# A graph layer in float32: two of four tiles of a unit multiplied in three float32r parts

## The edit

In pairs 1 to 7 (`0 < m < PAIRS`), the first ten of the sixteen units of each block are handled in another way. Of their four tiles, two are split: ScalarE writes a float32r copy of the turned `adj` tiles (`high`), GpSimd writes the rest, turned minus copy, as float32r over the turned data (`a_low`), and TensorE runs three float32r matmuls for such a tile, in place of one float32 matmul. The matching tiles of `L` are split once, at the end of pair 0. The other two tiles of the unit, and all tiles of the last six units, stay float32. The buffers for this take the room of two slots: six are left of eight. Some pieces of the row-wise work move by one or two units.

```diff
@@ -33,13 +34,23 @@
 PART = ALL_TILES // PARTS
 PART_UNITS = PERIOD // PARTS
 X_PARTS = 8
-IN_SLOTS = 8
+IN_SLOTS = 6
+SPLIT_STEPS = 5
+SPLIT_TILES = 2
+HIGH_SLOTS = 5
+HIGH_AHEAD = 3
+HIGH_L_AT = 23
+EVEN_STEPS = tuple(range(STEPS))
+ODD_STEPS = tuple(range(STEPS))
 X_SLOTS = (IN_SLOTS - 2, IN_SLOTS)
 JUNK_SLOT = IN_SLOTS - 3
 QUADS_OF_SP = (0, 1)
 QUADS_OF_ACT = (2, 3)
 X_OF_BOTH = 2
-FILLED_BY_SP = 4
+FILLED_BY_SP = 2
 FILL_AT = 14
 DMA = 16
 TURNED_EARLY = 4
...
@@ -48,8 +59,8 @@
 PAIR_PE = dict(project=1)
-PAIR_ACT = dict(lift=0, v_tanh=4, log=7, tanh=10, store=20)
-PAIR_DVE = dict(sums=7, y=9, squares=10, log_argument=11, m_norm=13, coefs=15, residual=17, variance=18, shift=19)
+PAIR_ACT = dict(lift=0, v_tanh=6, log=9, tanh=12, store=20)
+PAIR_DVE = dict(sums=7, y=10, squares=11, log_argument=12, m_norm=14, coefs=16, residual=18, variance=19, shift=20)
 EVEN_PE, EVEN_ACT, LOAD_X = 17, 16, 21
 LAST_ACT = dict(v_tanh=21, log=23, tanh=25, store=31)
 LAST_DVE = dict(sums=22, y=23, squares=24, log_argument=25, m_norm=27, coefs=28, residual=29, variance=30, shift=31)
...
@@ -93,12 +104,17 @@
         def next_place():
             return (nc.sbuf_base + 31) // 32 * 32
-        a_in = []
+        a_in, a_low = [], []
         for i in range(IN_SLOTS):
             if i == X_SLOTS[0]:
                 x_all = over("x_all", [P, ALL_TILES, D], F32, next_place())
+            a_low.append(over(f"a_low_{i}", [P, GROUPS, STEP_COLS], F32R, next_place()))
             a_in.append(sb(f"a_in_{i}", [P, GROUPS, STEP_COLS]))
+        a_high = sb("a_high", [P, HIGH_SLOTS, SPLIT_TILES, ROWS], F32R)
+        L_at = next_place()
         L = sb("L", [P, ALL_TILES, D])
+        L_low = over("L_low", [P, ALL_TILES, D], F32R, L_at)
+        L_high = sb("L_high", [P, 2 * SPLIT_STEPS * SPLIT_TILES, D], F32R)
         y = sb("y", [P, ALL_TILES, D])
         rows_at = next_place()
         sb("rows_place", [P, PARTS * Numbers.KINDS * PART])
...
@@ -165,7 +183,15 @@
             if m == 0:
                 step = n // 2
                 return step % 2, 2 * (step // 2) + n % 2
-            return divmod(n, PERIOD)
+            j, i = divmod(n, PERIOD)
+            return j, 2 * (ODD_STEPS if j else EVEN_STEPS)[i // 2] + i % 2
+        def is_split(u):
+            m, n = divmod(u, PAIR_UNITS)
+            return 0 < m < PAIRS and unit_at(m, n)[1] < 2 * SPLIT_STEPS
+        SPLITS = [u for u in range(PAIRS * PAIR_UNITS) if is_split(u)]
         def step_at(m, s):
             j, w = unit_at(m, 2 * s)
...
@@ -175,8 +201,15 @@
             return PAIR_UNITS - 2 if b == 0 else PERIOD * (b + 1)
-        def place(n):
-            return n // 2 % IN_SLOTS, UNIT_COLS * (n % 2)
+        def place(m, n):
+            return (PAIR_STEPS * m + n // 2) % IN_SLOTS, UNIT_COLS * (n % 2)
+        def split_of(w):
+            return (slice(UNIT_TILES * w, UNIT_TILES * w + SPLIT_TILES), slice(SPLIT_TILES * w, SPLIT_TILES * (w + 1)))
+        def columns_of(at):
+            return slice(at, at + SPLIT_TILES * R)
         CHAINS = [(2 * f, 2) for f in range(PAIRS - 1)] + [(BLOCKS - 2, 1), (BLOCKS - 1, 1)]
...
@@ -339,6 +372,12 @@
                                                   scalar=c_b[:, t % PART:t % PART + 1], in1=L[:, t, :],
                                                   op0=ALU.mult, op1=ALU.add)
                 last.then_inc(L_made, 1)
+            def low_L(w):
+                tiles, high = split_of(w)
+                dve.wait_ge(L_high_made, w + 1)
+                v.tensor_tensor(L_low[:, tiles, :], L[:, tiles, :], L_high[:, high, :].bitcast(F32), ALU.subtract)\
+                    .then_inc(L_low_made, 1)
             L_step = steps_of(dve, L_s["dve_step"], [0])
...
@@ -501,25 +540,41 @@
                 first.append((TURNED_EARLY + i - 4, lambda i=i: L_rows(i)))
             for i in range(PART_UNITS):
                 first.append((LATE_ROWS + i, lambda i=i: L_rows(PART_UNITS + i)))
+            first += [(PAIR_UNITS - 1, lambda w=w: low_L(w)) for w in range(2 * SPLIT_STEPS)]
             schedule(blocks, first, lambda m: [], chain, PAIR_DVE, LAST_DVE)
         @block.scalar
         def _(act):
             a = nc.scalar
-            def refills(m, n):
-                if n % 2 == 0:
-                    s = n // 2 - 1 + IN_SLOTS
-                    pair, s = m + s // PAIR_STEPS, s % PAIR_STEPS
-                    if pair < PAIRS and (pair, s) >= (0, IN_SLOTS):
-                        act.wait_ge(unit_multiplied, PAIR_UNITS * pair + 2 * (s - IN_SLOTS) + 2)
-                        load_adj(act, pair, s, QUADS_OF_ACT)
+            def refills(u):
+                g = u // 2 - 1 + IN_SLOTS
+                if u % 2 == 0 and IN_SLOTS <= g < PAIRS * PAIR_STEPS:
+                    act.wait_ge(unit_multiplied, u)
+                    load_adj(act, *divmod(g, PAIR_STEPS), QUADS_OF_ACT)
+            def high(u):
+                h = SPLITS.index(u)
+                slot, at = place(*divmod(u, PAIR_UNITS))
+                act.wait_ge(unit_turned, u + 1)
+                wait(act, split_multiplied, h - HIGH_SLOTS + 1)
+                a.activation(a_high[:, h % HIGH_SLOTS, :, :].rearrange("p i (g r) -> p g i r", r=R),
+                             a_in[slot][:, :, columns_of(at)].rearrange("p g (i r) -> p g i r", r=R), ACT.Copy)\
+                    .then_inc(high_made, 1)
             def blocks(m, hooks):
                 for n in range(PAIR_UNITS):
-                    refills(m, n)
+                    u = PAIR_UNITS * m + n
+                    refills(u)
                     run(hooks, n)
+                    if u + HIGH_AHEAD in SPLITS:
+                        high(u + HIGH_AHEAD)
+            def high_L(w):
+                tiles, high = split_of(w)
+                act.wait_ge(unit_multiplied, 4 * (w // 2) + w % 2 + 3)
+                a.activation(L_high[:, high, :], L[:, tiles, :], ACT.Copy).then_inc(L_high_made, 1)
             def lift_x(g):
                 act.wait_ge(x_turned, g + 1)
...
@@ -647,6 +702,7 @@
             load_adj(act, 0, X_SLOTS[0] + 1, QUADS_OF_ACT)
             first = list(zip((0, 2, 4), late))
             first += [(6 + w // 2, lambda w=w: scale_L(PART_UNITS + w)) for w in range(PART_UNITS)]
+            first += [(HIGH_L_AT + w // 2, lambda w=w: high_L(w)) for w in range(2 * SPLIT_STEPS)]
             schedule(blocks, first, front, chain, PAIR_ACT, LAST_ACT, lambda: lift_block(BLOCKS - 1))
             act.wait_ge(stored, QUADS * DMA * len(CHAINS))
...
@@ -663,6 +719,14 @@
                     pool.wait_ge(x_in[g // (PERIOD // X_PARTS)], PAIRS // X_PARTS * QUADS * DMA)
                 g_e.tensor_tensor(y[:, tiles, :], x_all[:, tiles, :], x_all[:, tiles, :], ALU.mult)\
                     .then_inc(x_squared, 1)
+            for h, u in enumerate(SPLITS):
+                slot, at = place(*divmod(u, PAIR_UNITS))
+                columns = columns_of(at)
+                turned = a_in[slot][:, :, columns].rearrange("p g (i r) -> p g i r", r=R)
+                rest = a_low[slot][:, :, columns].rearrange("p g (i r) -> p g i r", r=R)
+                rounded = a_high[:, h % HIGH_SLOTS, :, :].rearrange("p i (g r) -> p g i r", r=R)
+                pool.wait_ge(high_made, h + 1)
+                g_e.tensor_tensor(rest, turned, rounded.bitcast(F32), ALU.subtract).then_inc(low_made, 1)
         @block.tensor
         def _(pe):
...
@@ -671,18 +735,34 @@
             def blocks(m, hooks):
                 for n in range(PAIR_UNITS):
                     j, w = unit_at(m, n)
-                    b = 2 * m + j
-                    slot, at = place(n)
-                    if w == 0:
+                    b, u = 2 * m + j, PAIR_UNITS * m + n
+                    slot, at = place(m, n)
+                    begins = w == 0 if m == 0 else n % PERIOD == 0
+                    ends = w == PERIOD - 1 if m == 0 else n % PERIOD == PERIOD - 1
+                    if begins:
                         wait(pe, block_copied, b - 1)
                     if m == 0 and j == 0:
                         pe.wait_ge(L_made, w + 1)
-                    pe.wait_ge(unit_turned, PAIR_UNITS * m + n + 1)
+                    pe.wait_ge(unit_turned, u + 1)
                     bank = acc[j].rearrange("p (g r) -> p g r", r=R)
-                    for i in range(UNIT_TILES):
+                    whole = range(UNIT_TILES)
+                    if u in SPLITS:
+                        h = SPLITS.index(u)
+                        pe.wait_ge(L_low_made, w + 1)
+                        pe.wait_ge(low_made, h + 1)
+                        for i in range(SPLIT_TILES):
+                            rounded = a_high[:, h % HIGH_SLOTS, i, :]
+                            rest = a_low[slot][:, :, at + R * i:at + R * (i + 1)]
+                            tile, high = UNIT_TILES * w + i, SPLIT_TILES * w + i
+                            t_e.matmul(acc[j], L_high[:, high, :], rounded, start=begins and i == 0, stop=False)
```

(12 more changed lines are left out.)

## The computation

```python
h = h_mul(x, embed)                      # exp_map_zero(log_map_zero(x) @ embed)
h = h_add(h, embed_bias[None, :])
neigh = exp_map_zero(adj @ log_map_zero(h))       # L = log_map_zero(h)
out = h_mul(jnp.concatenate((x, neigh), axis=1), layer)
out = h_add(out, layer_bias[None, :])
result = _layernorm(x + out, axis=-1)
```

## The kernel as it stood

| | before |
|---|---|
| time, median of 3 (us) | 1006.95 (1006.94 to 1008.06) |
| profiled execution (us) | 1006.71 |
| its span (us) | 1004.9 |
| granted TensorE clock, mean | 0.981 |
| TensorE busy | 950.4 us (95%) |
| VectorE busy | 829.7 us (83%) |
| ScalarE busy | 136.1 us (14%) |
| GpSimd busy | 16.8 us (2%) |
| moved by DMA | 281.89 MB, mean 281 GB/s |

### Its profile

How to read it: one execution, slowest core, us unless ns; L and a number is a source line. 1 busy time by engine, 2 the same in 40 slices (tenths; PEclk the granted TensorE clock), 3 DMA queues, 4 the chain that set the end, 5 groups by cost and what they waited for, 6 DMA issues and landing times.

```text
span 1004.9 us, 7956 instructions
## 1 busy us (share of the span) xinstructions
PE 950.4 (95%) x2624; PEld 457.0 (45%) x2624; DVE 829.7 (83%) x1531; ACT 136.1 (14%) x314; POOL 16.8 (2%) x22
## 2 busy tenths in 40 slices
PE   6949999999999999999999999999999999999980
PEld 6813444544444444444444444444444444444440
DVE  4799999499948999399948999399947999399966
ACT  5941300110100010010100010010100010011111
POOL 5000000000000000000000000000000000000000
PEclk9979999999999999999999999999999999999995
DMA  9999999999999999999999999999999999999100
GB/s 206 212 276 337 319 332 313 310 282 321 276 334 308 301 316 301 329 271 314 290 338 316 278 309 300 330 269 321 279 339 323 279 316 298 329 271 323 32 11 11
DMA packets 297273, 281.89 MB, mean 281 GB/s; under 512 B 9872, under 2 KB 297232, under 8 KB 297232
## 3 DMA queue, kind: packets, MB, share of 16 engines
q1 hardware_dynamic: 147008, 142.10, 52.7%
q10 hardware_dynamic: 150224, 139.28, 49.9%
HBM read 277.15 MB, written 4.19 MB: 280 GB/s over the span
## 4 chain that ended last, share of the span: by engine, by line
PE 90%; DVE 8%; ACT 1%; issue 1%; DMA 1%; ACTq 0%; DVEq 0%
PE psum L683 85%; DVE a_in L255 2%; PE psum L728 2%; PE psum L707 1%; PE psum L715 1%; DVE L L338 1%; PE psum L729 1%; PE psum L696 1%; DMA x_all<-x 1%; DVE L_numbers L329 0%; DVE L_numbers L272 0%; DVE L_numbers L270 0%; DVE L_numbers L271 0%; ACT y L603 0%; DVE block_numbers L272 0%
## 5 line engine op out<-in xcount | busy, mean ns | idle before, releaser
L683 PE MATMUL psum<-a_in,L 128*128 128x512 f32 x2048 | 885.3, 594 | 16.4 <-DVE L L338 14.4
L683 PEld LDWEIGHTS psum<-a_in,L 128*128 128x128 f32 x2048 | 388.5, 190 | 500.5 <-issue 475.8
L255 DVE STREAM_TRANSPOSE a_in<-a_in 128x2048 f32<-128x2048 f32 x256 | 573.1, 2285 | 12.5 <-DMA a_in<-adj 10.3
L393 DVE COPY v_numbers<-psum 128x8 f32<-128x8 f32 (+1 forms) x9 | 1.5, 161 | 107.8 <-PE psum L729 107.8
L576 ACT ACTIVATE lifted<-psum 128x512 f32<-128x512 f32 x16 | 9.6, 597 | 440.8 <-issue 431.4
L603 ACT ACTIVATE y<-y,v_numbers 128x128 f32<-128x128 f32 x64 | 25.6, 481 | 116.2 <-PE psum L683 71.9
L728 PE MATMUL psum<-w_v,lifted 128*128 128x129 f32 x128 | 27.7, 306 | 1.2 <-ACT lifted L577 1.2
L728 PEld LDWEIGHTS psum<-w_v,lifted 128*128 128x128 f32 x128 | 20.6, 191 | 9.2 <-issue 6.7
L551 ACT ACT_TABLE_LOAD x12 | 15.4, 1283 | 50.1 <-PE psum L683 38.5
L567 ACT ACTIVATE L<-L,L_numbers 128x128 f32<-128x128 f32 x64 | 18.9, 386 | 11.7 <-DVE L_numbers L376 11.7
L555 ACT ACT_TABLE_LOAD x11 | 14.1, 1283 | 45.5 <-PE psum L683 45.5
(11 more groups left out here) (183 smaller groups left out, 307.7 us busy)
## 6 DMA issues: line engine op xcount, KB each, us to landing
a_in<-adj SPq DMA_DIRECT2D x264, 512.0 KB, 10.0
a_in<-adj ACTq DMA_DIRECT2D x248, 512.0 KB, 12.0
x_rows<-x ACTq DMA_DIRECT2D x32, 128.0 KB, 9.1
x_all<-x SPq DMA_DIRECT2D x28, 128.0 KB, 5.8
out<-y ACTq DMA_DIRECT2D x28, 128.0 KB, 5.5
x_all<-x ACTq DMA_DIRECT2D x4, 128.0 KB, 6.5
out<-y ACTq DMA_DIRECT2D x8, 64.0 KB, 1.8
w_embed<-embed ACTq DMA_DIRECT2D x1, 64.0 KB, 2.7
```

What stands on the lines that cost most here:

```text
L255: v.transpose(unit, unit).then_inc(unit_turned, 1)
L683: last = t_e.matmul(bank, L[:, UNIT_TILES * w + i, :], a_in[slot][:, :, at + R * i:at + R * (i + 1)], start=w == 0 and i == 0, stop=w == P ...
```

## Measured

Run time went up by 7.1%.

| | before | after |
|---|---|---|
| time, median (us) | 1006.95 | 1079.26 (1076.05 to 1080.76) |
| ratio to before | | 1.071 (95%: 1.0693 to 1.0727) |
| span of the profiled execution (us) | 1004.9 | 1078.9 |
| granted TensorE clock, mean | 0.981 | 0.950 |
| TensorE busy | 950.4 | 942.7 |

The account below looks back on a forecast made before the run. TensorE was taken to set the pace; 280 split tiles saving 0.216 us each, 60.5 us in all, would give 946.5 us, and 7 to 8 us of new waits make 954, between 944 and 978.

Parts of the forecast that it names:

- The kernel before runs at TensorE's pace, 0.864 us a tile, and 280 tiles are split.: In pairs 1 to 7, TensorE without gaps sets the pace; 7 pairs x 20 units x 2 tiles are split.
- A split tile saves 0.216 us, since a float32r matmul costs a quarter of a float32 tile: 60.5 us in all.: On TensorE, three float32r matmuls at an assumed 0.216 us take 0.648 in place of 0.864; all saving on the path.
- The rival that it costs 0.432 us: On TensorE, a split tile takes 1.296 us, adding 121 us: 1128 us; slower by over 0.2% had chance 0.06.
- TensorE's new waits are 7 to 8 us in all.: TensorE's waits behind late data and transposes cost about 1 us a pair, raising 946.5 to 954 us.
- GpSimd fits, with 2.1 us in a split unit of 3.0 us.: In split units, GpSimd's work alone fits, estimated from twice the size of its 1.042 us operation.
- VectorE's bunched row work: Behind a pair's start, VectorE loses lead; its 93.9 us of work are 88% of the new pair.
- DMA or VectorE, slowed beside a busy GpSimd, could become the pace, with 983 us.: Milder miss: at 310 GB/s a pair's 34.6 MB take 111.6 us, 3.4 less than before; no chance of its own.

## Review

### Why the prediction was wrong

The forecast was 954 us, between 944 and 978. Measured were 1079.3, on the other side of the 1007 of the kernel before.

- **The kernel before runs at TensorE's pace, 0.864 us a tile, and 280 tiles are split.** Right: TensorE was idle for 2.0 of 910.4 us, and the trace after has 280 split tiles.
- **A split tile saves 0.216 us, since a float32r matmul costs a quarter of a float32 tile: 60.5 us in all.** Mis-sized, in the right direction: the quarter was assumed, and a float32r matmul took 0.235 us from start to start, a split tile 0.705, so 280 of them save 45 us. The rival that it costs 0.432 us did not come in.
- **TensorE's new waits are 7 to 8 us in all.** This step failed and turned the sign. TensorE was idle for 80.9 us of its stretch in place of 2.0, and some 38 us more went into matmuls at the lower clock behind the gaps (mean granted clock 0.96 in place of 1.00; its busy time fell by 7 us in place of 45): 79 + 38 - 45 = 72 us slower.
- **GpSimd fits, with 2.1 us in a split unit of 3.0 us.** Its size was near (2.37 us), but what was asked was throughput; what mattered is what its reads do to VectorE, and the latency. The prediction named VectorE's bunched row work, and ScalarE and GpSimd behind it, and put almost no price on them. VectorE's lead over TensorE, from the end of a unit's transpose to its first matmul, was already down to 8 us at its lowest before the change; with six slots and no split it was 4. Copy (1.06 us) and rest (2.37 us) with their signals need 3.6 us of it.
- **DMA or VectorE, slowed beside a busy GpSimd, could become the pace, with 983 us.** For VectorE this came in, and it is the nearest that the prediction came to the cause: VectorE was busy for 113 us more, of which only 4 us are new work (the split of `L`). But the price was taken from the DMA rate and was the wrong one: DMA moved 282 GB/s in a stretch of 115 us after, less than the 310 of before, and SyncE's queue waited 820.5 us for TensorE to free slots (718.4 before).

**The main cause.** A split unit now passes through VectorE's transpose, ScalarE's copy and GpSimd's rest before TensorE can multiply it, and in units 17 to 24 of each pair, where VectorE has little lead, these stages are slower than TensorE. With all copies and rests made and waited for, but every tile multiplied in float32, the kernel took 1096.5 us (one run) beside 1009.7; the faster matmuls gave back some 17 of their 45 us. What sets the pace there is VectorE, whose row-wise work is held while GpSimd reads: 71.9 of TensorE's 80.9 us of idle time lie before units whose copy began as soon as they were turned, and VectorE took 23.2 us for three of these units in place of 16.0. Just behind it lies a second limit, ScalarE's queue, which shows once the first is gone. The parts, each by a kernel that lacks it:

- Six slots and the moved schedule without any split: a ratio to the kernel before of 1.0064, about 6.5 us.
- GpSimd's reads, which hold VectorE: with memsets of about the same length in their place VectorE's busy time fell from 943 to 854 us, and TensorE's waits for units just turned from 71.9 to 22.0 us. But the ratio fell only from 1.071 to 1.0573, 14 us, since the waits for copies that ScalarE made late rose from 6.3 to 48.7 us.
- The length of GpSimd's step: with a rest of one sixteenth (0.32 us in place of 2.37) the ratio was 1.0234, 34 us less again; the waits for units just turned fell to 4.5 us, those for late copies to 42.7.
- What is left: six slots without a split cost 6.5 us and the matmuls save 45, so the kernel with that short rest should have run at about 968 us (1007 + 6.5 - 45), and took 1034. TensorE's gap there, 5.4 to 6.5 us in each pair and 41.3 us in all, ends each time with a copy that ScalarE made only after scaling the finished rows (3.17 us) and issuing their stores (5.4 to 6.4 us); some 22 us more went into matmuls at the lower clock. A seventh slot gave nothing (1033.3 us). With stores and row loads moved behind the last copy the gap moved to the next pair and grew, again behind ScalarE's issues. That copies stand in ScalarE's queue is shown; that all of these 65 us would come back without it is not, since no kernel with the transfers off ScalarE and still on two queues was run. Nor was one run in which GpSimd reads nothing and ScalarE's queue is free as well, so how the two limits share the 72 us stays open.

The GPSIMD Engine Reference of the Trainium skill (section Key points) says that GpSimd shares its SBUF interfaces with VectorE and contends with instructions with two SBUF inputs or in a 2-port mode. The trace agrees: `tensor_tensor` on 128 x 8 took 1.97 us and ended with GpSimd's subtract, and all 112 transposes that ran beside a rest kept their 2.29 us.

### What to carry to other kernels

A share of busy time says whether an engine fits, not whether it can stand in a chain: before a stage is put in front of the engine that sets the pace, look up the smallest lead of its feeder (here 8 us, at one place of each pair) and set the whole latency of the new stages against it, with everything else that their in-order queues hold there. An engine that issues large transfers is a bad place for such a stage, as an issue can last microseconds: the same four stores held ScalarE for 2.0 us before and for 5.4 us in the kernel with a rest of one sixteenth. Where VectorE has its densest stretch of two-input operations, a long GpSimd operation with reads costs VectorE nearly that operation's whole length. And where an experiment takes a limit away and the time hardly moves, look where the wait has gone before calling the limit small: here 50 us of waits for VectorE turned into 42 us of waits for ScalarE.

### What the runs showed of the hardware

- A float32r matmul of 128 x 128 by 512 cost 0.235 us at full clock and 0.43 us at a granted clock of 0.51, against 0.864 for float32 in two records of 0.432.
- While GpSimd subtracted (two inputs from SBUF), VectorE's operations with two SBUF inputs and float32 `tensor_scalar` stood still until it ended, for up to 2.2 us; transposes, and `scalar_tensor_tensor` with one input in PSUM (2.16 us for eight, with GpSimd busy beside it), did not. While GpSimd ran memsets, `tensor_tensor` was free (0.17 us) but `tensor_scalar` on float32 took 0.385 us on average in place of 0.161, and a copy within SBUF 0.96 us in place of 0.17, each ending with a memset.
- One queue whose transfers load 32 partitions each moved 215 GB/s, and its engine waited for slots in only 70 of 1360 us; two such queues moved 310 over a stretch of 115 us and up to 349. Whether the one queue or the 32 partitions set the rate is not separated.
- The issue of a transfer of `adj` by ScalarE took 0.5 us in the median before, and 2.1 us where the refills had fallen behind.
